# Cross-attention in a decoder layer: units alternate between two sequences, results scaled on VectorE

**Trace summary.** How to read it: one execution, slowest core, us unless ns; L and a number is a source line. 1 busy time by engine, 2 the same in 40 slices (tenths; PEclk the granted TensorE clock), 3 DMA queues, 4 the chain that set the end, 5 groups by cost and what they waited for, 6 DMA issues and landing times.

```text
span 240.2 us, 4489 instructions; the slowest of 8 cores (235.8 to 240.2 us)
## 1 busy us (share of the span) xinstructions
PE 202.9 (84%) x1488; PEld 131.3 (55%) x1496; DVE 188.8 (79%) x371; ACT 130.1 (54%) x372; POOL 84.0 (35%) x97
## 2 busy tenths in 40 slices
PE   7376576689899799799799886999999988899980
PEld 2244364546656656656656543644355667687750
DVE  0389999995999999999999966844778787533374
ACT  2534476545627647658566475440389887433330
POOL 8426447225335427327227224360243231000002
PEclk9769799967999999999999997999999999999997
DMA  5999999999999999999899991000000000000002
GB/s 123 170 173 167 166 186 178 156 203 194 191 192 168 179 220 166 193 197 218 127 152 199 206 199 39 0 0 3 0 0 4 1 3 3 0 3 0 3 0 87
DMA packets 8085, 26.83 MB, mean 112 GB/s; under 512 B 1184, under 2 KB 1632, under 8 KB 8064
## 3 DMA queue, kind: packets, MB, share of 16 engines
q0 software_dynamic: 3744, 14.81, 37.2%
q1 hardware_dynamic: 3696, 11.35, 21.8%
q10 hardware_dynamic: 624, 0.39, 0.8%
HBM read 40.77 MB, written 0.59 MB: 172 GB/s over the span
## 4 chain that ended last, share of the span: by engine, by line
PE 66%; issue 13%; DVE 10%; ACT 4%; DMA 3%; POOL 2%; POOLq 0%; ACTq 0%; DVEq 0%
PE ring L797 10%; PE ring L798 8%; PE ps_o L852 5%; PE acc L809 5%; PE acc L810 5%; PE acc L811 5%; PE ps_s L824 4%; PE ring L878 4%; DMA w<-in_w_qkv 3%; PE acc L929 2%; PE acc L930 2%; PE ps_p L841 2%; PE acc L901 2%; PE ring L920 2%; PE ring L921 2%
## 5 line engine op out<-in xcount | busy, mean ns | idle before, releaser
L797 PE MATMUL ring<-xh,w 128*128 128x256 f16 x192 | 48.8, 288 | 22.0 <-issue 14.9
L425 ACT ACTIVATE part<-ring,sc_qkv 128x256 f32<-128x256 f32 x48 | 23.0, 479 | 50.7 <-PE ring L798 48.5
L589 DVE SCALAR_TENSOR_TENSOR part<-ring,sc_qkv,part 128x256 f32<-128x256 f32 x96 | 45.0, 475 | 5.6 <-ACT part L425 5.1
L798 PE MATMUL ring<-xl,w 128*128 128x256 f16 x192 | 48.8, 289 | 0.0
L797 PEld LDWEIGHTS ring<-xh,w 128*128 128x128 f16 x192 | 19.7, 103 | 38.7 <-issue 26.9
L371 POOL TENSOR_TENSOR q_rot<-q_rot,q_sw 128x512 f32<-128x512 f32 x16 | 20.4, 1275 | 31.7 <-DVE q_rot L290 24.6
L290 POOL TENSOR_TENSOR q_js<-q_all,table 128x512 f32<-128x512 f32 x16 | 21.2, 1323 | 21.1 <-DVE q_all L589 21.1
L809 PE MATMUL acc<-wo,oh 128*128 128x512 f16 x64 | 25.6, 400 | 0.0
L810 PE MATMUL acc<-wo_low,oh 128*128 128x512 f16 x64 | 25.3, 395 | 0.0
L811 PE MATMUL acc<-wo,ol 128*128 128x512 f16 x64 | 25.0, 391 | 0.0
L443 ACT ACTIVATE prob<-ps_s,top 128x64 f32<-128x64 f32 x64 | 19.1, 325 | 7.5 <-DVE top L632 7.5
(11 more groups left out here) (126 smaller groups left out, 467.6 us busy)
## 6 DMA issues: line engine op xcount, KB each, us to landing
s_rows<-s_parts SPq DMA_DIRECT2D x8, 1024.0 KB, 18.3
w<-in_w_qkv POOLq DMA_DIRECT2D x6, 768.0 KB, 27.3
wo<-in_w_out POOLq DMA_DIRECT2D x8, 512.0 KB, 29.4
w<-in_w_ffn POOLq DMA_DIRECT2D x5, 768.0 KB, 17.8
w<-in_w_qkv POOLq DMA_DIRECT2D x6, 256.0 KB, 11.8
x<-in_x_t SPq DMA_DIRECT2D x2, 256.0 KB, 5.5
r<-in_x_nat SPq DMA_DIRECT2D x1, 512.0 KB, 23.1
x<-in_ctx_nat SPq DMA_DIRECT2D x1, 512.0 KB, 11.7
```

The lines of the kernel that those rows point to most:

```text
L425: nc.scalar.activation(part[:, n % 3, 0, :], ring[2 * n % RING][:, 0:TOK], ACT.Copy, scale=sc_qkv[:, g, i, 0:1]).then_inc(act_scaled, 1)
L589: nc.vector.scalar_tensor_tensor(out, ring[(2 * n + c // 2) % RING][:, c % 2 * TOK:(c % 2 + 1) * TOK], sc_qkv[:, g, block_i, c:c + 1], par ...
L797: nc.tensor.matmul(out, lhs, xh[:, c, :], start=True, stop=False)
L798: m = nc.tensor.matmul(out, lhs, xl[:, c, :], start=False, stop=True)
```

**Timings so far.**

| | before |
|---|---|
| time, median of 3 runs | 242.13 us (242.0 to 242.72) |
| profiled execution: its time | 242.01 us |
| its span, slowest core | 240.2 us (cores 235.8 to 240.2) |
| TensorE busy (matmuls) | 202.9 us, 84% |
| VectorE busy | 188.8 us, 79% |
| ScalarE busy | 130.1 us, 54% |
| GpSimd busy | 84.0 us, 35% |
| score matmuls of cross-attention, first and last start | 170.9 and 194.7 us |

**Task.**

```python
def _L0_xattn_ref(k, q, v):               # k = v = context, q = x; per sequence 64 x 512
    scores = jnp.einsum('bcn,bcm->bnm', k, q) / jnp.sqrt(jnp.float32(64))
    attn = jax.nn.softmax(scores, axis=-1)             # 512 x 512 per sequence
    out = jnp.einsum('bnm,bcm->bcn', attn, v)
    return out
x = _layernorm(x + _L0_attn_ref(x, ...), axis=-1)
x = _layernorm(x + _L0_xattn_ref(ctx_4096, x, ctx_4096), axis=-1)
x = _layernorm(x + _L0_ffn_ref(x, ...), axis=-1)
```

**Modification.** The units alternate between the two halves of a tile. Scores of units u and u + 1 (both halves, same `n`) are issued together at even u, the three matmuls of one interleaved with those of the other, and the wait ahead of the pair is for the exponential of unit u - 2. Where before the scores of u waited for the exponential of u - 3, the pair at u waits for that of u - 2. The scaling by the inverse sum moves from ScalarE to VectorE, behind the low part of unit u - 2 in its program.

```diff
         def unit(u):
-            return u // (2 * KC), u // KC % 2, u % KC
+            return u // (2 * KC), u % 2, u // 2 % KC
...
# ScalarE
-                if u >= 5:
-                    v = u - 5
-                    j, half, n = unit(v)
-                    act.wait_ge(c_values, v + 1)
-                    act.wait_ge(cinv_ready, v + 1)
-                    nc.scalar.activation(un[:, j, n, rows_of(half)], v_bank[v % 2], ACT.Copy,
-                                         scale=cinv[:, v:v + 1]).then_inc(un_ready, 1)
...
# VectorE
-            for u in range(UNITS + 2):
+            for u in range(UNITS + 5):
...
+                if u >= 5:
+                    v = u - 5
+                    j, half, n = unit(v)
+                    dve.wait_ge(c_values, v + 1)
+                    dve.wait_ge(cinv_ready, v + 1)
+                    nc.vector.tensor_scalar(un[:, j, n, rows_of(half)], v_bank[v % 2], cinv[:, v:v + 1], None,
+                                            ALU.mult).then_inc(un_ready, 1)
...
# TensorE
             for u in range(UNITS + 7):
-                if u < UNITS:
-                    j, half, n = unit(u)
+                if u < UNITS and u % 2 == 0:
+                    j, _, n = unit(u)
                     pe.wait_ge(x1h_ready, j + 1)
-                    if u >= 3:
-                        pe.wait_ge(c_exp, u - 2)
+                    if u >= 2:
+                        pe.wait_ge(c_exp, u - 1)
                     part_of = slice(n * P, (n + 1) * P)
                     for q, (left, right) in enumerate(((ch, x1h), (cl, x1h), (ch, x1l))):
                         if right is x1l:
                             pe.wait_ge(x1l_ready, j + 1)
-                        ins = nc.tensor.matmul(c_bank[u % 3], left[rows_of(half), j, part_of], right[rows_of(half), j, :],
-                                               start=(q == 0), stop=(q == 2))
-                    ins.then_inc(c_scores, 1)
+                        for half in range(2):
+                            ins = nc.tensor.matmul(c_bank[(u + half) % 3], left[rows_of(half), j, part_of],
+                                                   right[rows_of(half), j, :], start=(q == 0), stop=(q == 2))
+                            if q == 2:
+                                ins.then_inc(c_scores, 1)
```

**Forecast.** The prediction took TensorE to bound the middle of cross-attention before the change and VectorE after it. It summed 242.1 - 2.2 (middle) - 0.5 (tail) + 0.6 (start) = 240.0 us, range 238.4 to 241.9.

**Effect.** The kernel now needs 1.6% more time.

| | before | after |
|---|---|---|
| time, median | 242.06 us (6 runs, 241.69 to 242.72) | 246.14 us (6 runs, 244.59 to 248.46) |
| ratio, 95% interval | | 1.016 (1.012 to 1.020) |
| profiled execution: time, span | 242.01, 240.2 us | 244.59, 242.8 us |
| stage: first score matmul to first feed-forward matmul | 31.4 us on all 8 cores | 33.6 us on 3 cores, 34.4 to 35.3 us on 5 |
| from there to the end | 37.9 us on all 8 cores | 37.9 or 38.0 us on 5 cores, 38.7 to 39.1 us on 3 |

A forecast was written before the change was run, and what follows sets the result against it.

The forecast's parts named there:

- TensorE bounds the middle; a pair's scores cost what a unit's did: Middle of cross-attention: TensorE bounds at 1.69 us a unit; overlapping halves save about 0.32 us a unit, leaving 1.37 us.
- VectorE becomes the limit, 1.50 to 1.55 us a unit, 2.2 us gained over 13 units: Middle: VectorE, given the scaling, reaches 1.47 us, with waits 1.50 to 1.55; 0.17 us gained on each of some 13 units.
- The start loses 0.6 us: Start of cross-attention: the third unit's scores wait for the first exponential and delay the first transpose, about 0.6 us lost.
- The tail gains 0.5 us from the idler ScalarE: Tail of cross-attention, where units wait on latencies: an idler ScalarE gains about 0.5 us.

**Why the prediction was wrong.**

The forecast was 240.0 us, 2 us faster; the kernel takes 246.1 us, 4 us slower. The main cause is that the change trades a TensorE-bound stage for one that waits on handovers between engines: at full clock cross-attention takes 33.6 us in place of 31.4. The larger part of that, 1.3 us, comes of the scaling's place in VectorE's program at the end of the stage, and 0.9 us comes of the pairs' waits. TensorE's idle stretches cost some cores their clock on top, for stages of 34.4 to 35.3 us and up to 1.2 us more in the feed-forward. With the scaling alone put back on ScalarE the kernel took 1.003 times the kernel before (0.999 to 1.007) and no longer 1.016 times (1.012 to 1.020).

- **TensorE bounds the middle; a pair's scores cost what a unit's did.** Right in mechanism. Transposes start 0.76 us behind a pair of units' scores, 0.75 us behind one unit's before. (Half of 0.75 us is 0.37 us a unit; the sum took 0.32 us.) But the sum gave 13 of the 16 units the TensorE-bound pace of 1.69 us, and the kernel before has it in seven steps only; its last four take 1.83 us. The Trainium skill (TensorE: Matmul & The Clock Gate, Part 3, The mechanism) says that matmuls in different row groups overlap, and the trace agrees. It also says that matmuls start strictly in program order; with the six matmuls issued three and three they still started two by two, so here the measurement decides against it.
- **VectorE becomes the limit, 1.50 to 1.55 us a unit, 2.2 us gained over 13 units.** This failed. The pace is 1.64 us, and stays there (3.27 us a pair) with the scaling back on ScalarE, so VectorE's load isn't the limit in the middle. The chain of waits runs pair scores, transposes, values, ScalarE's high-part copy and exponential, and back to the next pair, which waits for that exponential because three score banks can't hold two pairs. This loop is read from the trace; no run cuts one link of it in the middle and leaves the rest alone, so which link is the cheapest to cut stays open. From unit 6 to unit 14 the gain was 0.7 us (13.26 us against 13.95), 0.6 us of it behind unit 10, where the kernel before slows to 1.83 us.
- **The start loses 0.6 us.** Right in kind, mis-sized: 1.6 us by unit 6. With a fourth score bank, so that a pair waits for the exponential one unit further back, units 2, 4 and 6 started earlier than in the kernel before (unit 6 at 7.49 us behind the first, against 7.57 before and 9.17 changed), so the whole loss is the pair's wait.
- **The tail gains 0.5 us from the idler ScalarE.** Wrong in sign: it lost 1.3 us (11.1 us from unit 14's scores on, 9.9 before). The tail waits for VectorE, which on core 1 was busy for 2.00 and 1.92 us of two stretches of 2.00 us there. The last four scalings stand in its program between the last residue and the low part of x2 and wait there for value matmuls, 0.9 us of the loss. With the scaling on ScalarE the tail is 9.8 us; the scaling moved alone makes it 11.2 us.
- **The clock.** Not in the sum at all. I counted idle TensorE as free. The changed kernel lost its clock within the stage on five of eight cores, the kernel before on none. With idle matmuls in the waits all eight cores kept full clock and stages of 33.4 us.

At full clock the parts add up: 0.9 us for the pairs (1.6 lost at the start, 0.7 won back in the middle) and 1.3 us for the scaling, 2.2 us in all. Averaged over the eight cores of the two profiled executions, the way from the first scores to the end grew by 3.4 us (69.28 to 72.65 us), so the lower clock takes the other 1.2 us. On a single core it took up to 2.8 us. What it adds to the time of the slowest core is not shown: that also depends on when the core arrives, and the run with idle matmuls (ratio 1.000 to 1.027) doesn't settle it. Why one core lost its clock and another with the same program did not, no run here shows.

**What to carry to other kernels.**

When two units are issued together to share TensorE, count the buffers for both: with one bank too few, the pair waits for the newest result and the time saved on TensorE comes back as a wait. Before a small operation moves to another engine, look at where it lands in that engine's program at the end of the stage, not only at the average load. And where a tuned stage keeps TensorE busy, price the idle time that a change leaves on it: it may cost the clock for this stage and the next.

**What the runs showed of the hardware.**

- Score matmuls on partitions 0 to 63 and 64 to 127 ran at the same time also when issued three on one half and then three on the other: six 64x512 matmuls in 0.76 us, and started two by two (184.18, 184.40 and 184.61 us).
- The granted clock fell to 0.50 in stretches whose waits were short: on one core TensorE was busy for 1.34 and 0.77 of 2.00 us in the two stretches before, and its longest single wait there was 1.68 us. Other cores with the same waits kept 1.00.
- Score matmuls started 0.14 us after the exponential's end when TensorE sat idle in the wait, and 0.05 us after it with idle matmuls ahead of the wait.
